# Second mixture of experts: TensorE's two address loads split around the down products, and the router of tiles 4 and 5 put ahead of turning tiles 6 and 7

### Which function is being tuned?

```python
def _L1_ffn_ref(hidden_states, gate_w, Wg, Wu, Wd, cWg, cWu, cWd):
    x = hidden_states.reshape(T, H)
    logits = x @ gate_w.T
    rw = jax.nn.softmax(logits, axis=-1)
    _, sel = jax.lax.top_k(jax.nn.sigmoid(logits), TOP_K)          # TOP_K = 4
    w = jnp.take_along_axis(rw, sel, axis=-1)
    w = w / w.sum(axis=-1, keepdims=True)
    cw_large = jnp.zeros((T, NUM_EXPERTS), x.dtype).at[rows, sel].add(w)
    cw_small = jnp.zeros((T, NUM_CHUNK), x.dtype).at[rows, sel // GROUP].add(w)
    large = _moe(x, Wg, Wu, Wd, cw_large)     # silu(x Wg) * (x Wu) * weight, then Wd
    small = _moe(x, cWg, cWu, cWd, cw_small)
    return large + SMALL_SCALE * small        # 0.05
```

### What does the change do?

Three things. TensorE reads the large expert's address of step n+1 ahead of down (n-1), as before, and the small expert's address behind it. SyncE waits for the tables first and reads both row addresses of step 0 ahead of its wait for the scatters, not behind it. The logits of tiles 4 and 5 are made ahead of turning tile 6, and ScalarE takes their scores ahead of copying the turned tiles 6 and 7.

```diff
@@ -440,8 +440,13 @@
                     sp.wait_ge(o_ready, 5 * NT)
                 ready = w_early if c < EARLY else w_middle if c < MIDDLE else w_late
                 sp.dma_start(at(CHUNK_KB[c], CHUNK), a["f1_w"][c]).then_inc(ready, 16)
+            sp.wait_ge(e_tabs, 1)
+
+            def row_address(i, h):
+                return sp.value_load(where[0:1, 2, 2 * i + h:2 * i + h + 1], min_val=0, max_val=DUMMY * P)
+
+            first = [row_address(0, h) for h in range(2)]
             sp.wait_ge(s_scat, 16 * NT * K1)
-            sp.wait_ge(e_tabs, 1)
             for i in range(STEPS):
                 if i >= 8:
                     sp.wait_ge(e_xt, i - 7)
@@ -449,7 +454,7 @@
                 if i >= 4:
                     sp.wait_ge(row_ld[i % 4], 32 * (i // 4))
                 for h in range(2):
-                    row = sp.value_load(where[0:1, 2, 2 * i + h:2 * i + h + 1], min_val=0, max_val=DUMMY * P)
+                    row = row_address(i, h) if i else first[h]
                     sp.dma_start(rows1[HALF * h:HALF * h + HALF, i % 8, :], slots[bass.ds(row, HALF), :]).then_inc(row_ld[i % 4], 16)
             for i in range(8):
                 sp.wait_ge(s_put[i], 16 * STEPS // 8)
@@ -1056,8 +1061,10 @@
                         mm = pe.transpose(ps[i % 2][:, c * P:(c + 1) * P], rows1[:, i % 8, c * P:(c + 1) * P], ident)
                     mm.then_inc(e_xt, 1)
 
-                def addresses(i):
+                def large_address(i):
                     at_large[i] = pe.value_load(where[0:1, 0, 2 * i:2 * i + 1], min_val=72 * 256, max_val=200 * 256 - 640)
+
+                def small_address(i):
                     at_small[i] = pe.value_load(where[0:1, 1, 2 * i:2 * i + 1], min_val=72 * 256, max_val=200 * 256 - 768)
 
                 def gates(i):
@@ -1096,7 +1103,8 @@
                     pe.matmul(dst[0:HALF, :], aT2[:, i % 2, 1, 0:HALF], mem[:, bass.ds(at_small[i] + 4 * IC1, D)], start=False, stop=True)
                     pe.matmul(dst[HALF:P, :], aT2[:, i % 2, 1, HALF:P], WB[i % 4][:, down0:down0 + D], start=False, stop=True).then_inc(e_dn, 1)
 
-                addresses(0)
+                large_address(0)
+                small_address(0)
                 rows_turned(0)
                 for n in range(STEPS + 1):
                     if n + 1 < STEPS:
@@ -1106,9 +1114,11 @@
                     if n < STEPS:
                         gates(n)
                     if n + 1 < STEPS:
-                        addresses(n + 1)
+                        large_address(n + 1)
                     if n >= 1:
                         down(n - 1)
+                    if n + 1 < STEPS:
+                        small_address(n + 1)
 
             def parts_summed():
                 pe.wait_ge(e_y, STEPS)
@@ -1149,8 +1159,8 @@
                 outputs_layer1(t)
                 if t >= 6:
                     normed_turned(4, t - 2)
+            logits_layer1(1)
             normed_turned(4, 6)
-            logits_layer1(1)
             normed_turned(4, 7)
             logits_layer1(2)
             dispatch_layer1()
@@ -1863,9 +1873,6 @@
                    .then_inc(e_exp, 1)
 
             def experts_layer1():
-                route_scores(1)
-                route_scores(2)
-
                 def rows_turned(i):
                     act.wait_ge(e_xt, i + 1)
                     if i >= 2:
@@ -1912,8 +1919,10 @@
                 if half == 1:
                     act.wait_ge(e_pos, 1)
                 cross_attention(1, half * UNITS // 2, (half + 1) * UNITS // 2)
-            for t in range(4, NT):
-                normed_turned(4, t)
+            for r in (1, 2):
+                for t in range(*HALVES[r]):
+                    normed_turned(4, t)
+                route_scores(r)
             experts_layer1()
```

### Where does the old version spend its time?

The page is one execution under the profiler, slowest core; times in us unless marked ns, Lnnn a source line. Parts: engine busy times, 40 slices in busy tenths (PEclk is TensorE's granted clock), DMA queues, the critical chain, the costliest instruction groups (busy, mean ns, idle before and its releaser), DMA issues.

```text
span 1361.3 us, 22946 instructions
## 1 busy us (share of the span) xinstructions
PE 1196.1 (88%) x7487; PEld 760.2 (56%) x7487; DVE 868.7 (64%) x2150; ACT 609.6 (45%) x1522; POOL 425.9 (31%) x569
## 2 busy tenths in 40 slices
PE   7687999899976968979999999999979991899995
PEld 3454665566853427646668436665336661555554
DVE  1587887755279896566663887756876644355552
ACT  1246777688182110246730016750237732566650
POOL 2162774554100001335540004440064424122232
PEclk9899999999978988989997999999989995899998
DMA  8064998000011000210012000000061035232215
GB/s 306 8 208 138 324 324 263 17 1 1 1 32 46 1 0 1 78 63 1 2 42 91 1 0 1 1 1 1 0 236 46 1 129 218 78 88 84 82 51 163
DMA packets 61171, 106.51 MB, mean 78 GB/s; under 512 B 5312, under 2 KB 49856, under 8 KB 57792
## 3 DMA queue, kind: packets, MB, share of 16 engines
q1 hardware_dynamic: 57216, 94.29, 20.7%
q0 software_dynamic: 3840, 10.75, 2.2%
HBM read 57.44 MB, written 47.59 MB: 77 GB/s over the span
## 4 chain that ended last, share of the span: by engine, by line
PE 69%; DVE 18%; issue 4%; POOL 4%; ACT 1%; DMA 1%; SPq 0%; POOLq 0%; DVEq 0%; ACTq 0%
PE ps L739 8%; PE ps L728 7%; PE ps L1019 5%; PE ps L720 4%; PE ps L748 4%; PE ps L721 4%; PE ps L1076 3%; PE ps L1071 3%; PE ps L850 2%; PE ps L688 2%; POOL mem L1959 2%; PE ps L1094 2%; PE ps L998 2%; PE ps L922 2%; PE ps L902 1%
## 5 line engine op out<-in xcount | busy, mean ns | idle before, releaser
L1959 POOL TENSOR_SCALAR mem<-mem 128x512 f32<-128x512 f32 x256 | 178.0, 700 | 312.9 <-DVE mem L1246 309.5
L1241 DVE TENSOR_REDUCE mem<-ps 128x1 f32<-128x512 f32 x256 | 175.5, 687 | 112.1 <-PE ps L721 103.5
L1759 ACT ACTIVATE mem<-ps,mem 128x512 f32<-128x512 f32 x256 | 177.3, 696 | 16.1 <-DVE mem L1241 12.1
L728 PE MATMUL ps<-mem 128*128 128x128 f32 x1024 | 160.5, 280 | 15.7 <-POOL mem L1959 15.1
L728 PEld LDWEIGHTS ps<-mem 128*128 128x128 f32 x1024 | 119.7, 142 | 70.8 <-POOL mem L1959 51.8
L1752 ACT ACTIVATE mem<-ps 128x512 f32<-128x512 f32 x192 | 116.0, 606 | 92.6 <-PE ps L728 92.4
L720 PE MATMUL ps<-rounded_at 128*128 128x512 f32 x256 | 125.9, 492 | 11.6 <-DVE rounded_at L1230 7.7
L739 PE MATMUL ps<-mem 128*64 128x256 f32 x1024 | 124.9, 386 | 2.4 <-ACT mem L1752 2.4
L1727 ACT ACTIVATE rounded_at<-ps 64x512 fp32r<-64x512 f32 x64 | 37.9, 592 | 178.8 <-PE ps L1000 160.8
L721 PE MATMUL ps<-rounded_at 128*128 128x512 f32 x256 | 103.9, 406 | 0.0
L1934 POOL TENSOR_SCALAR mem<-mem 128x1 f32<-128x1 f32 x48 | 9.2, 192 | 275.1 <-DVE mem L1181 256.0
(11 more groups left out here) (275 smaller groups left out, 2672.9 us busy)
## 6 DMA issues: line engine op xcount, KB each, us to landing
slots<-mem SPq DMA_DIRECT2D x15, 2312.0 KB, 10.1
mem<-in_f_w_dram SPq DMA_DIRECT2D x16, 1024.0 KB, 9.4
mem<-slots SPq DMA_DIRECT2D x96, 68.0 KB
mem<-in_f_w_dram SPq DMA_DIRECT2D x24, 256.0 KB, 3.2
mem<-in_x_wq_dram SPq DMA_DIRECT2D x2, 2048.0 KB, 13.3
mem<-in_x_wo_dram SPq DMA_DIRECT2D x2, 2048.0 KB, 8.5
mem<-parts SPq DMA_DIRECT2D x16, 256.0 KB, 6.0
mem<-in_x_wqr_dram SPq DMA_DIRECT2D x1, 1536.0 KB, 6.8
```

Of the source, the lines that this page charges most:

```text
L728: mm = pe.transpose(ps[3 + j % 2][:, k * P:(k + 1) * P], PR[j % 6][:, k * P:(k + 1) * P], ident)
L1241: dve.tensor_reduce(nmax[:, i % 8:i % 8 + 1], ps[SB[lay][i % len(SB[lay])]][:, :], AX.X, ALU.max, negate=True)\
L1759: act.activation(PR[i % 6], ps[SB[lay][i % len(SB[lay])]][:, :], ACT.Exp, bias=nmax[:, i % 8:i % 8 + 1], accum_out=esum[:, i % 8:i % 8 + 1 ...
L1959: pool.tensor_scalar(PR[i % 6], PR[i % 6], rinv[:, i % 8:i % 8 + 1], 1.0, ALU.mult, ALU.mult)\
```

### How long did it take before?

| | |
|---|---|
| time, median of 3 runs | 1355.98 us (1354.77 to 1362.33) |
| profiled execution, its own time | 1363.55 us |
| its span in the profile | 1361.3 us |
| TensorE busy | 1196.1 us (88%) |
| VectorE busy | 868.7 us (64%) |
| ScalarE busy | 609.6 us (45%) |
| GpSimd busy | 425.9 us (31%) |
| first down product to last, expert loop | 1169.82 to 1325.86 us, 47 steps |

### Did it help?

New time over old: 0.9941, so faster.

| | before | after |
|---|---|---|
| time, median of 13 executions | 1355.26 us | 1346.66 us |
| ratio, 95% interval | | 0.9941 (0.9928 to 0.9953) |
| profiled execution, its own time | 1363.55 us | 1348.64 us |
| its span | 1361.3 us | 1346.4 us |
| first down product to last | 1169.82 to 1325.86: 156.04 us | 1164.65 to 1310.49: 145.84 us |

The kernel is 0.6% faster, 8.0 us by the ratio (6.4 to 9.8). The spans differ by 14.9 us, more than the times: VectorE's residual addition of tile 7, up to which both kernels run the same program, starts at 1121.12 us before and at 1117.35 us after. These 3.8 us are the spread of single executions, and so stages are compared from that addition on. From there to the end the profiled executions differ by 11.1 us, still more than the medians: the one before took 1363.55 us, 8.3 us over its median, so its loop may be longer than is usual too.

The account below looks back on a forecast made before the run. The prediction took TensorE's own program order to bound the expert loop, at 3.32 us a step. It summed 7 us (loop), 1.4 us (SyncE) and 0.5 us (router) to about 9 us: 1347.3 us, range 1342.0 to 1354.0.

Parts of the forecast that it names:

- The loads cost about half a microsecond each, and the hole ahead of the down products is theirs: TensorE's expert loop: an address load costs about half a microsecond of sequencer; two lose about 0.2 us of a step.
- The load behind the down products is mostly covered: TensorE's expert loop: the down products' queued work of nearly 0.9 us should cover most of the load moved behind them.
- Three quarters of the ceiling of 10 us, 7 us: Expert loop: the two address loads lose some 10 us in all, the most to gain; 7 us of it was forecast.
- 1.4 us for SyncE's two early addresses: Ahead of the loop: with addresses in registers, SyncE's first two row transfers save about 0.8 and 0.6 us, 1.4 us.
- 0.5 us for the router's new order: Router: logits of tiles 4 and 5 made while VectorE norms tile 7, about 0.5 us less ahead of GpSimd's scatters.
- The way to a slower kernel: Expert loop: small address uncovered behind the down products, steps of 3.6 us, near 1368 us; slower by over 0.5%: 0.08.

### Why was the prediction right, and where a term of it was off?

**Main cause.** The expert loop lost time in most of its 48 steps because TensorE read two addresses into registers ahead of the down products. With both there, its weight load stood idle for 0.45 us a step ahead of the first down product, about 0.2 us of which delayed the products, and a step took 3.32 us on average. With one of them behind the down products that idle time is gone and each step takes 3.12 us: first down product to last, 145.8 us instead of 156.0 in the profiled executions. The split alone, with the rest of the kernel as before, took 1347.95 us against 1354.96 us (ratio 0.9950, 0.9935 to 0.9965); everything else of the change without the split took 1353.58 us (0.9982, 0.9966 to 0.9998). So some 7 of the 8 us are the split's (4.7 to 8.8 by the interval of the split alone).

**"The loads cost about half a microsecond each, and the hole ahead of the down products is theirs."** Right in kind; the size was low. The profile lists the sequencer's own instructions (PEldq) when it is asked for the source line of a read. Before the change, in a step whose last gate product started at 1209.70 us, the two reads (L1060, L1061) and the wait ahead of the down products (L1092) were

```profile
L1060 PEldq TENSOR_LOAD <-mem x1: 311/311/311, 1208.6 to 1208.6; - x1
L1061 PEldq TENSOR_LOAD <-mem x1: 306/306/306, 1209.3 to 1209.3; - x1
L1092 PEldq EVENT_SEMAPHORE  x1: 51/51/51, 1210.0 to 1210.0; - x1
```

A read took the sequencer 0.65 to 0.70 us here from its start to the next instruction, 0.31 us of it the load itself; over the loop the mean was 0.65 to 0.67 us in every kernel. The two ended after the last gate product had started, and the down products, which the engine could have taken 0.22 us behind it, started 0.47 us behind it, at 1210.17 us. ScalarE's idle time of 1.00 us gave a low estimate since its sequencer starts the first of its two reads while the engine still works (after the change at 1221.08 us, when the Silu runs to 1221.44). A third load ahead of the down products raised the mean step from 3.32 to 3.75 us, 0.43 us for one load, and the time to 1380.8 us in one execution.

**"The load behind the down products is mostly covered."** Right, and it was too careful: the load is covered in full. The gap of the weight load ahead of turning rows was 0.39 us with no load there, with one and with two; with both addresses behind the down products the kernel took 1345.68 us, the same as the changed one. With four there a hole of about 1 us opened and steps took 4.15 us. So two loads, 1.3 us, just fit behind the down products and not quite two ahead of them.

**Why the places differ.** Behind the gates, ScalarE and VectorE work for about a microsecond until the activations can be turned: after the change the last gate product starts at 1220.64 us, its Silu at 1221.08, VectorE's products end at 1221.92 and activations are turned from 1222.11. The down products are TensorE's work for just this time. Loads ahead of them hold back that work; behind them only the short turning of rows is left to issue. The sequencer's record of this step has the small address's read, then the wait ahead of turning the activations (L1092), then the first wait of the next gates (L1073):

```profile
L1068 PEldq TENSOR_LOAD <-mem x1: 307/307/307, 1220.6 to 1220.6; - x1
L1092 PEldq EVENT_SEMAPHORE  x1: 51/51/51, 1221.4 to 1221.4; - x1
L1073 PEldq EVENT_SEMAPHORE  x1: 51/51/51, 1222.0 to 1222.0; - x1
```

In the 41 steps seen between 1180 and 1310 us the last of these comes 0.05 us behind the end of VectorE's products each time: the sequencer stands there until the activations are ready, and a read in front of that wait costs nothing while any of the wait is left. From the one instruction to the other it is 0.54 us on average with one read behind the down products, 0.34 us with two and 0.13 us with four, where no wait is left and the sequencer, busy with four reads of 0.65 us, sets the step itself:

```profile
L1094 PEldq EVENT_SEMAPHORE  x1: 51/51/51, 1225.1 to 1225.1; - x1
L1075 PEldq EVENT_SEMAPHORE  x1: 51/51/51, 1225.2 to 1225.2; - x1
```

What stays argued is why steps before the change came in two lengths. The Trainium skill, page "Perfetto Trace Analysis", section "Sequencer Loop", says that the sequencer pushes engine instructions into a queue and starts executing control instructions in its microcode. The trace agrees: in the step at 1209 us the reads run while gate products issued ahead of them are still at work, and the down products behind them start only when both reads are over.

**"Three quarters of the ceiling of 10 us, 7 us."** The size came out, in part by luck. By the times the split alone is worth 6.8 us. But no quarter of the loss remained: steps fell to the floor of 3.12 us, where little below 3.15 us had been expected. The ceiling itself was read from a long execution, 1363.55 us against a median of 1355.26 us. Its loop took 156.0 us, 10.2 us more than the changed kernel's; that of the kernel with all but the split, profiled in an execution at its median, took 153.1 us, 7.3 us more. A ceiling somewhat high and a share somewhat low made up for each other.

**"1.4 us for SyncE's two early addresses."** Right: TensorE's first turned rows came 36.21 us behind VectorE's addition of tile 7 instead of 37.58, 1.37 us less.

**"0.5 us for the router's new order."** This step failed: GpSimd's first scatter of tiles 4 and 5 comes 11.16 us behind the addition of tile 7, against 11.12 before. The scores did come sooner (VectorE starts on the logits 2.38 us behind the addition instead of 2.90), but ScalarE now copies the turned tiles 6 and 7 only behind these scores, so their logits start at 1123.97 us, take 1.92 us, and stand in TensorE's order ahead of the ranks of tiles 4 and 5. VectorE waits 0.67 us for those ranks, and the half microsecond is given back. With the ranks ahead of these logits the first scatter came 10.52 us behind the addition, about the gain that was forecast (one trace of each).

**The way to a slower kernel**, half a microsecond open in each step ahead of turning rows (1368 us), did not come about: no such hole was seen even with both loads there. It needed more than two loads in that place.

The forecast sum of 9 us was thus close in total, 8.0 us measured (1346.66 us against a forecast of 1347.3), with the loop's and SyncE's shares about as forecast and the router's share above what it gave.

### What carries over to other kernels?

Reading an address from memory into a register is work of the sequencer, 0.65 us on TensorE here, that no busy time shows. In the waits and the timeline it is seen only as "issue" ahead of the next instruction; the view of its source line has its start and its end, and the view of the next wait's line how long the sequencer stood idle. Put such loads behind whatever can already be issued and ahead of a wait that would stop the engine anyway; how many fit there is soon measured by reading an address twice. When one part of a chain is put ahead of another, follow what is pushed back on each engine: the freed half microsecond of the router was lost to one group of products that had slid ahead of its next link.

### What did the runs show of the hardware?

TensorE's clock did not return at the same distance in each execution. Granted clock in stretches of 2 us (the third last column; ahead of it the busy times of PE, PEld, DVE, ACT and POOL, behind it the DMA share and GB/s), the changed kernel, whose first rows are turned at 1153.56 us:

```profile
1162.00:1164.00 2.00, 2.00 (x12) 1.20 (x12) 0.44 (x3) 1.09 (x3) 0.00 (x0) 0.50 0.26 67
1164.00:1166.00 2.00, 2.00 (x15) 1.15 (x12) 0.66 (x3) 0.48 (x2) 0.00 (x0) 0.75 0.16 41
```

and the kernel with the split alone, whose first rows are turned at 1154.68 us:

```profile
1158.00:1160.00 2.00, 2.00 (x12) 1.27 (x12) 0.00 (x0) 1.66 (x3) 0.00 (x0) 0.50 0.19 45
1160.00:1162.00 2.00, 1.49 (x10) 0.62 (x6) 0.45 (x2) 0.36 (x1) 0.00 (x0) 0.94 0.26 68
```

In both, TensorE had been idle ahead of its first turned rows, for 14.0 us in the changed kernel and 15.4 us with the split alone, and stood at a granted clock of 0.50, that is 1.2 GHz. It then worked through the first steps at that level until the clock went to 1.00, 2.4 GHz, around 11 us behind the first turned rows in the changed kernel's execution and around 5.5 us in that of the split alone. From the first turned rows to the first down product this is 10.9 us against 8.9 us: two microseconds that are no part of the change. The Trainium skill, page "TensorE: Matmul & The Clock Gate", section "What's actually happening", says of the start of a kernel that the same kernel can run a different number of matmuls cold from run to run; these two executions, of kernels that differ little, fit it. The logits of tiles 6 and 7 were slow for the same reason: in the changed kernel eight products took 1.08 us at a granted clock of 1.00 just behind the cross-attention (tiles 4 and 5) and 1.92 us behind an idle time of 3.66 us (tiles 6 and 7), at a granted clock of 0.50 from 1124 to 1126 us.
